# A token-and-pick table of slots from one-hot products; expert tiles gathered and scattered one by one; plain loads in the combine stage

## What was changed

The scatter to `x_slots` is replaced by an inverse table. The slot number of each of the 20 x 128 picks is split into tile and place; one-hot rows (`rows`) multiplied on TensorE with the pick's own place and number give, for every slot, the token and the pick that it holds (`of_slot`). Token rows are stored in order in `x_rows` by ScalarE's queue. The experts stage gathers each `x` tile by the table and scatters each `y` tile to `y_rows`, in order of picks, with indirect DMAs on GpSimd. The combine stage reads `y_rows` with ten plain loads. The zeroing of `x_slots` goes; only the last tiles of `y_rows` are zeroed. `combine_stage` waits for one load a tile. Constants for the table (`row_places`, `tile_bounds`, `pick_index`, `own_place`) are loaded beside the others.

```diff
@@ -31,8 +31,9 @@
 HID = 704
 TOPK = 2
 TILES = (TOKENS * TOPK + EXPERTS * (P - 1)) // P
-SLOTS = (TILES + 2) * P
 NT = -(-TOKENS // P)
+PICKS = TOPK * NT
+CHUNK_PICKS = 5
 STEPS = P // IMAGES
...
             sp.wait_ge(zero_ready, 1)
-            for slots, n in ((x_slots[0:TILES * P], TILES), (y_slots[TILES * P:], SLOTS // P - TILES)):
-                sp.dma_start(slots.rearrange("(n q) e -> q n e", q=P),
-                             zero[:].rearrange("q (a e) -> q a e", a=1).broadcast_to([P, n, E])).then_inc(emptied, 16)
-            sp.wait_ge(emptied, 32)
+            last = y_rows.rearrange("(k n q) e -> q k n e", k=TOPK, q=P)[:, :, NT - 1]
+            sp.dma_start(last, zero[:].rearrange("q (k e) -> q k e", k=1).broadcast_to([P, TOPK, E])).then_inc(emptied, 16)
...
 
         @block.gpsimd
         def _(pool):
-            pool.wait_ge(slots_ready, 2)
-            for p in range(NT):
-                for slot in (slot_hi, slot_lo):
-                    pool.indirect_dma_start(x_slots, bass.IndirectOffsetOnAxis(ap=slot[:, p:p + 1], axis=0),
-                                            xf[:, p, :], None, bounds_check=SLOTS - 1, oob_is_err=False
-                                            ).then_inc(scattered, 16)
-            pool.wait_ge(scattered, 16 * 2 * NT)
+            pool.wait_ge(places_ready, 1)
+            pool.wait_ge(x_out, 16 * NT)
+            for t in range(2):
+                gather(pool, x, x_rows, of_slot, t, x_in)
 
         @block.tensor
...
+            pe.wait_ge(values_ready, 2)
+            for c in range(PICKS):
+                pe.wait_ge(rows_ready, c // CHUNK_PICKS + 1)
+                mm = pe.matmul(ps[:, 6, 0:2 * TILES], rows[:, c], value[:, c].rearrange("q v t -> q (v t)"),
+                               start=(c == 0), stop=(c == PICKS - 1))
+            mm.then_inc(table_done, 1)
...
+            for t in range(NT):
+                act.wait_ge(xf_ready, t + 1)
+                act.dma_start(x_rows[t * P:(t + 1) * P], xf[:, t]).then_inc(x_out, 16)
             act.wait_ge(chain, 2)
             act.activation(pb[:], lg[:], ACT.Exp).then_inc(e_ready, 1)
...
+            def per_pick(ap, n):
+                return ap.rearrange("q (c a) -> q c a", a=1).broadcast_to([P, PICKS, n])
+
+            def per_tile(ap, n):
+                return ap.rearrange("q (a t) -> q a t", a=1).broadcast_to([P, PICKS, n])
+
+            slot = slots[:].rearrange("q k p -> q (k p)")
+            then(dve.tensor_tensor(past[:], per_pick(slot, TILES + 1), per_tile(bounds[:], TILES + 1), ALU.is_ge))
+            then(dve.tensor_reduce(tile_of[:], past[:], AX.X, ALU.add))
+            then(dve.scalar_tensor_tensor(out=in_tile[:], in0=tile_of[:], scalar=-float(P), in1=slot, op0=ALU.mult, op1=ALU.add))
+            then(dve.tensor_tensor(inside[:], past[:, :, 0:TILES], past[:, :, 1:TILES + 1], ALU.subtract))
+            dve.tensor_scalar(value[:, :, 0], inside[:], own_place[:, 0:1], None, ALU.mult).then_inc(values_ready, 1)
+            dve.tensor_tensor(value[:, :, 1], inside[:], per_pick(pick[:], TILES), ALU.mult).then_inc(values_ready, 1)
+            for c in range(0, PICKS, CHUNK_PICKS):
+                some = in_tile[:, c:c + CHUNK_PICKS].rearrange("q (c a) -> q c a", a=1).broadcast_to([P, CHUNK_PICKS, P])
+                dve.tensor_tensor(rows[:, c:c + CHUNK_PICKS], some,
+                                  place[:].rearrange("q (a x) -> q a x", a=1).broadcast_to([P, CHUNK_PICKS, P]), ALU.is_equal
+                                  ).then_inc(rows_ready, 1)
...
+            dve.wait_ge(table_done, 1)
+            then(dve.tensor_copy(table[:].rearrange("q v t -> q (v t)"), ps[:, 6, 0:2 * TILES]))
+            then(dve.scalar_tensor_tensor(out=packed[:], in0=table[:, 1], scalar=float(P), in1=table[:, 0], op0=ALU.mult, op1=ALU.add))
+            then(dve.tensor_scalar(empty[:], table[:, 1], 0.0, float(2 * PICKS * P), ALU.is_equal, ALU.mult))
+            then(dve.tensor_scalar(wrap[:], table[:, 1], NT + 1.0, float(-NT * P), ALU.is_ge, ALU.mult))
+            then(dve.scalar_tensor_tensor(out=places[:, 1], in0=packed[:], scalar=-float(P), in1=empty[:], op0=ALU.add, op1=ALU.add))
+            then(dve.scalar_tensor_tensor(out=packed[:], in0=packed[:], scalar=-float(P), in1=wrap[:], op0=ALU.add, op1=ALU.add))
+            then(dve.tensor_scalar(places[:, 0], packed[:], 0.0, None, ALU.max))
+            dve.tensor_copy(of_slot[:], places[:]).then_inc(places_ready, 1)
+            for f, w in ((hi, w_hi), (lo, w_lo)):
+                then(dve.tensor_tensor(t0[:], pos[:], each(f), ALU.is_equal))
+                then(dve.tensor_tensor(t0[:], t0[:], comb[:], ALU.mult))
+                then(dve.tensor_reduce(w[:], t0[:], AX.X, ALU.add))
...
+def gather(pool, x, x_rows, of_slot, t, x_in):
+
+    pool.indirect_dma_start(x[:, t % 2], None, x_rows, bass.IndirectOffsetOnAxis(ap=of_slot[:, 0, t:t + 1], axis=0),
+                            bounds_check=NT * P - 1, oob_is_err=False).then_inc(x_in[t % 2], 16)
...
+def experts_stage(nc, ps, wg, wu, wd, w_in, wd_in, tile_expert, of_slot, x, x_in, x_rows, y_rows, ident):
...
+        @block.gpsimd
+        def _(pool):
+            for t in range(TILES):
+                if t + 2 < TILES:
+                    pool.wait_ge(xt_done, t + 1)
+                    gather(pool, x, x_rows, of_slot, t + 2, x_in)
+                pool.wait_ge(y_ready, t + 1)
+                pool.indirect_dma_start(y_rows, bass.IndirectOffsetOnAxis(ap=of_slot[:, 1, t:t + 1], axis=0), y[:, t % 2], None,
+                                        bounds_check=PICKS * P - 1, oob_is_err=False).then_inc(y_out[t % 2], 16)
             for s in range(2):
-                sp.dma_start(x[:, s], tile(x_slots, s)).then_inc(x_in[s], 16)
-
-            def cycle(c, s, loop):
-                if loop or c + 2 < TILES:
-                    sp.wait_ge(xt_done, c + 1)
-                    sp.dma_start(x[:, s], tile(x_slots, c + 2)).then_inc(x_in[s], 16)
-                if loop or c >= 1:
-                    sp.wait_ge(y_ready, c)
-                    sp.dma_start(tile(y_slots, c - 1), y[:, 1 - s]).then_inc(y_out[1 - s], 16)
-
-            cycles(sp, cycle)
-            for s in range(2):
-                sp.wait_ge(y_out[s], 16 * (TILES // 2))
+                pool.wait_ge(y_out[s], 16 * (TILES // 2))
...
-def combine_stage(nc, r, slot_hi, slot_lo, w_hi, w_lo, y_slots, out):
+def combine_stage(nc, r, w_hi, w_lo, y_rows, out):
...
-        y = m.sb("y_rows", [P, 2, NT, E])
+        y = m.sb("y_picks", [P, NT, TOPK, E])
...
-        @block.gpsimd
-        def _(pool):
-            for t in range(NT):
-                for k, slot in enumerate((slot_hi, slot_lo)):
-                    pool.indirect_dma_start(y[:, k, t], None, y_slots,
-                                            bass.IndirectOffsetOnAxis(ap=slot[:, t:t + 1], axis=0),
-                                            bounds_check=SLOTS - 1, oob_is_err=False).then_inc(y_in[t], 16)
-
         @block.vector
         def _(dve):
             for t in range(NT):
-                dve.wait_ge(y_in[t], 32)
+                dve.wait_ge(y_in[t], 16)
                 for k, w in enumerate((w_hi, w_lo)):
                     if k:
                         dve.wait_ge(added[0], t + 1)
-                    dve.scalar_tensor_tensor(out=r[:, t], in0=y[:, k, t], scalar=w[:, t:t + 1],
+                    dve.scalar_tensor_tensor(out=r[:, t], in0=y[:, t, k], scalar=w[:, t:t + 1],
                                              in1=r[:, t], op0=ALU.mult, op1=ALU.add).then_inc(added[k], 1)
 
         @block.sync
         def _(sp):
+            for t in range(NT):
+                sp.dma_start(y[:, t], y_rows.rearrange("(k n q) e -> n q k e", k=TOPK, q=P)[t]).then_inc(y_in[t], 16)
```

More of the change, by code:

```diff
@@ L679, in ring, with cell_output_stage @@
             step(2 * i + s, s, False)
-def cell_output_stage(nc, ps, o, o_in, h_all, xh_all, xnT, ident, wo, g1, w_in, x_slots, y_slots):
+def cell_output_stage(nc, ps, o, o_in, h_all, xh_all, xnT, ident, wo, g1, w_in, y_rows):
     RING = 4
@@ L710, in _ @@
             sp.wait_ge(zero_ready, 1)
-            for slots, n in ((x_slots[0:TILES * P], TILES), (y_slots[TILES * P:], SLOTS // P - TILES)):
-                sp.dma_start(slots.rearrange("(n q) e -> q n e", q=P),
-                             zero[:].rearrange("q (a e) -> q a e", a=1).broadcast_to([P, n, E])).then_inc(emptied, 16)
-            sp.wait_ge(emptied, 32)
+            last = y_rows.rearrange("(k n q) e -> q k n e", k=TOPK, q=P)[:, :, NT - 1]
+            sp.dma_start(last, zero[:].rearrange("q (k e) -> q k e", k=1).broadcast_to([P, TOPK, E])).then_inc(emptied, 16)
+            sp.wait_ge(emptied, 16)
         @block.scalar
@@ L1129, in _, with router_stage @@
                 dve.tensor_tensor(h_all[:, i], xh_all[:, i], h_all[:, i], ALU.add).then_inc(r_ready, 1)
-def router_stage(nc, d, ps, hh, const, c_in, wg, wu, wd, w_in, wd_in, slot_hi, slot_lo, w_hi, w_lo,
```

(68 more changed lines are left out.)

## The program it belongs to

```python
def _moe(x, w_router, wg, wu, wd):
    xf = x.reshape(-1, E)
    probs = jax.nn.softmax(xf @ w_router, axis=-1)
    topw, topi = jax.lax.top_k(probs, TOP_K)              # TOP_K = 2, NUM_EXPERTS = 8
    topw = topw / jnp.sum(topw, axis=-1, keepdims=True)
    combine = jnp.sum(jax.nn.one_hot(topi, NUM_EXPERTS, dtype=xf.dtype) * topw[..., None], axis=1)
    g = jax.nn.silu(jnp.einsum('td,xdh->txh', xf, wg))    # HIDDEN = 704
    u = jnp.einsum('td,xdh->txh', xf, wu)
    eo = jnp.einsum('txh,xhd->txd', g * u, wd)
    return jnp.einsum('txd,tx->td', eo, combine)
```

## Where the time went without the edit

| | |
|---|---|
| time, median of 3 runs | 855.11 us (853.31 to 861.0) |
| profiled execution, its own time | 860.79 us |
| span of the profile | 859.0 us |
| TensorE busy | 645.4 us (75%) |
| VectorE busy | 361.1 us (42%) |
| GpSimd busy | 356.4 us (41%) |
| chain that ended last: gather instructions of the combine stage, and issue time between them | 1.4% and 1.4% of the span |
| idle of GpSimd before its combine gathers | 240.7 us |
| zeroing of `x_slots`, one DMA of 3328 KB, issue to landing | 11.8 us |
| load of one expert tile / store of its result, 128 KB, issue to landing | 2.0 / 1.7 us |
| VectorE operation on 128x80 / 128x208 / 128x352 elements | 0.24 / 0.38 / 0.53 us |
| load of all down weights, 6144 KB, issue to landing | 33.8 us |

### One profiled run, no edit

How to read it: one execution, slowest core, us unless ns; L and a number is a source line. 1 busy time by engine, 2 the same in 40 slices (tenths; PEclk the granted TensorE clock), 3 DMA queues, 4 the chain that set the end, 5 groups by cost and what they waited for, 6 DMA issues and landing times. The chain is left out here.

```text
span 859.0 us, 13403 instructions
## 1 busy us (share of the span) xinstructions
PE 645.4 (75%) x4580; PEld 412.5 (48%) x4581; DVE 361.1 (42%) x743; ACT 289.7 (34%) x603; POOL 356.4 (41%) x338
## 2 busy tenths in 40 slices
PE   4988668668787884597788885602999999999930
PEld 4655323223333332465577764501667666666620
DVE  2677745455565563624566753530111111111113
ACT  1433525445555555600344442200222222222200
POOL 3576658778889990025665610053000000000035
PEclk9999969999999996789699997555999999999975
DMA  8364379999999954100000002992010101010014
GB/s 293 101 169 134 102 184 222 218 208 211 213 211 214 221 125 133 50 0 14 3 2 0 0 0 79 417 403 74 19 37 24 37 24 37 24 37 24 25 61 134
DMA packets 52547, 96.27 MB, mean 112 GB/s; under 512 B 17400, under 2 KB 40984, under 8 KB 47512
## 3 DMA queue, kind: packets, MB, share of 16 engines
q1 hardware_dynamic: 50584, 90.46, 39.0%
q0 software_dynamic: 1920, 5.25, 1.9%
HBM read 76.15 MB, written 18.22 MB: 110 GB/s over the span
## 5 line engine op out<-in xcount | busy, mean ns | idle before, releaser
L556 POOL TENSOR_TENSOR new_state<-beta,state 128x1024 f32<-128x1024 f32 x76 | 178.6, 2364 | 36.2 <-DMA beta<-beta_rows 25.0
L602 DVE TENSOR_TENSOR new_state<-new_state,ps 128x1024 f32<-128x1024 f32 x76 | 92.8, 1221 | 89.3 <-POOL new_state L556 47.3
L563 ACT ACTIVATE state<-new_state 128x1024 f32<-128x1024 f32 x76 | 80.3, 1057 | 104.2 <-DVE new_state L602 104.2
L1517 POOL DMA_INDIRECT y_rows<-y_slots,slot_hi x10 | 10.0, 1003 | 240.7 <-PEq L58 237.9
L1475 DVE TENSOR_TENSOR hidden<-ps,gate 128x352 f32<-128x352 f32 x52 | 27.3, 525 | 166.2 <-ACT gate L1459 166.2
L634 PE MATMUL ps<-delta,keys_turned 32*128 32x256 f32 x608 | 56.3, 437 | 35.8 <-DVE delta L597 35.3
L1419 PE MATMUL ps<-expert_wd,hiddenT 128*128 (+1 forms) x312 | 76.8, 388 | 1.0 <-ACT hiddenT L1452 1.0
L1406 PE MATMUL ps<-expert_wg,xT_tile 128*128 x208 | 72.0, 470 | 0.6 <-ACT xT_tile L1443 0.6
L1406 PE MATMUL ps<-expert_wu,xT_tile 128*128 x208 | 71.3, 466 | 0.0
L1419 PEld LDWEIGHTS ps<-expert_wd,hiddenT 128*128 128x128 f32 (+1 forms) x312 | 55.2, 190 | 15.4 <-issue 9.9
L634 PEld LDWEIGHTS ps<-delta,keys_turned 32*128 32x128 f32 x608 | 26.8, 189 | 71.7 <-issue 71.7
(11 more groups left out here) (203 smaller groups left out, 1086.6 us busy)
## 6 DMA issues: line engine op xcount, KB each, us to landing
beta<-beta_rows SPq DMA_DIRECT2D x38, 1024.0 KB, 16.0
expert_wd<-in_wd SPq DMA_DIRECT2D x1, 6144.0 KB, 33.8
expert_wg<-in_wg SPq DMA_DIRECT2D x8, 704.0 KB
expert_wu<-in_wu SPq DMA_DIRECT2D x8, 704.0 KB
beta_rows<-betas SPq DMA_DIRECT2D x40, 128.0 KB, 2.3
tok_x<-in_xT SPq DMA_DIRECT2D x10, 384.0 KB, 4.2
x_slots<-empty_slot SPq DMA_DIRECT2D x1, 3328.0 KB, 11.8
x_tile<-x_slots SPq DMA_DIRECT2D x26, 128.0 KB, 2.0
```

Source lines behind the costliest of these rows:

```text
L556: pool.tensor_tensor(Tb[a][:], beta[t % AHEAD][:, HALF * W * a:HALF * W * (a + 1)], S[a][:], ALU.mult).then_inc(t_ready[a], 1)
L563: act.activation(S[a][:], Tb[a][:], ACT.Tanh).then_inc(s_ready[a], 1)
L602: dve.tensor_tensor(tb, tb, ps[:, U:U + HALF, W * a:W * a + W], ALU.subtract).then_inc(a_ready[a], 1)
```

## A guess before measuring

The prediction took TensorE as full in the expert tiles and GpSimd's scatters and gathers as setting head and tail. Minus 9, plus 2.5, plus 5, minus 16 made minus 17.5: 837.5 us, range 826 to 849.

## On the chip

Change in run time: +1.1%.

The kernel after took 867.78 us (median of 15 runs, 861.24 to 872.87); the kernel before took 856.66 us (15 runs, 853.31 to 862.19). The ratio of the runs is 1.0112, with a 95% interval of 1.0081 to 1.0144: the change made the kernel slower by 9.6 us (6.9 to 12.3). A ratio is formed from the runs within 1.5% of their kernel's fastest and is not the quotient of the two medians, which is 1.0130 here. The forecast was 837.5 us, faster by 17.5.

A forecast was written before the change was run, and what follows sets the result against it.

The forecast's parts named there:

- 0.2 us a tile: Expert tiles: gather of tile t+3 behind scatter of tile t lands about when TensorE wants it; 5 us in all.
- the constant 2.8 us: Expert tiles: time counted from a gather's issue to its landing, within the wait from y copy to turn.
- The strongest way to a slower end: Expert tiles: scatters and gathers wait 1 us or more longer, period about 10.2, 870 us; slower by over 1% got 0.06.
- Head: minus 9, plus 2.5: Slots to first expert tile: table replaces scatters, minus 9 us; ten ScalarE stores ahead of the exponential cost 2 to 3.
- Tail: minus 16: After the experts: loads replace 20 gathers, start near 830, take about 10 us; end near 843, minus 16 us.

## Afterwards

### Why the prediction was wrong

**The outcome.** The change made the kernel slower by 9.6 us because its new order in the expert tiles costs more than the head and the tail give back. In the profiles the expert tiles became 24.8 us longer, while the stretch ahead of them became 7.6 us shorter and the stretch behind them 11.4 us. The cause is GpSimd's order: it scatters the result of a tile and only then gathers the `x` tile that TensorE turns about 5 us after that result was copied, so that y copy, scatter, gather, turn and down products form a closed chain of 9.5 us and more, where TensorE's own work for a tile is 8.55 us. With the gather moved one tile earlier in that order, and the same gathers and scatters otherwise, the experts took 228.6 us instead of 254.1 and the kernel took 840.07 us, faster than the kernel before (ratio 0.9856, 0.9786 to 0.9926).

**The step that failed: 0.2 us a tile.** The prediction laid out this very chain, compared the landing of the gather (705.5 to 706.0) with the moment at which TensorE wanted the tile (705.82), and counted 0.2 us a tile, 5 us in all; 24.8 us were measured. (Its 8.65 us a tile is one of two distances that alternate, 8.65 and 8.44; the period before is 8.55.) For the arrival this was near: in the profile after the turn came at 705.84, 4.96 us after the end of the y copy, against 4.92 before, the weight load ahead of it 0.3 us later than before. What was missed has two parts.

1. The price of a wait is not only the wait. The link from the turn to the next y copy was left as it had been. Before, TensorE never stopped between the turn of `x` and the down products, and the y copy came 3.31 us after the turn. After, it came 4.14 us after it, though the turn was hardly late. With the read of the expert number placed ahead of the wait for `x`, and nothing else changed, this fell to 3.40 us and the kernel took 848.3 us instead of 867.78. In the mean of the 23 periods the three are 3.25, 4.04 and 3.33 us. So a read that stands behind a wait, and was done ahead of time as long as that wait never held, is exposed once it holds: 0.70 us a tile. The read itself is 0.30 us of it (`TENSOR_LOAD` in the trace); the rest goes with what follows it, such as the check of its range. And since it lies within the closed chain, it delays the next gather too. In the profiles it accounts for 16.0 of the 24.8 us.
2. The landing time was taken as the constant 2.8 us. In 16 of the 23 periods of the stage's body the turn came 2.76 to 2.93 us after the issue of the gather, but in 7 of them it came 3.31 to 3.85 us after it, 5.9 us in all over 2.83 each. In a chain without slack each of these is paid in full; the mean is 3.09. The seven are not chance: in the traces of all four kernels that gather, the gathers of the same seven tiles, 6, 9, 14 and 22 to 25, counted from 0, land in 3.3 to 3.8 us, and those of all other tiles in 2.7 to 3.1 us. By the sizes of the packets of their scatters (slots that hold no pick are not written) these tiles hold 43, 42, 14, 13, 0, 0 and 0 picks of 128, and every other tile 84 or more. For such an empty slot the kernel gathers row 0 of `x_rows`, so the seven gathers read one row 85 to 128 times over. That this repetition is what makes them late is the likely cause and not shown: no run points the empty slots at different rows. In the kernel in which the gather has a period of slack the seven are as late, and its period is 8.55 throughout. The Trainium skill, DMA: Bandwidth & Descriptors, section on the anatomy of one DMA on the GpSimd path, gives about 2.0 us plus bytes over 436 GB/s, an estimate of 2.3 us for 128 KB; the trace has 2.3 to 2.4 us for the scatters that write 42 rows or more, and 2.7 us at the least for the gathers, so for gathers of 1 KB rows the measurement decides.

The strongest way to a slower end was named with the right mechanism, this loop, but with another cause in it (each scatter and gather waiting 1 us or more longer) and a size of 37 us; GpSimd's wake-up of 0.81 us was as counted.

**Head: minus 9, plus 2.5.** That is 6.5 us shorter, and 7.6 were measured. The table came out faster than counted: 20 products took 8.75 us, 0.44 each, not 0.5 to 0.6. The ten stores ahead of the exponential cost 3.9 us, not 2 to 3: issuing them took ScalarE 2.6 us past the logits, as counted, but the load of the exponential's table, 1.28 us, had run ahead of the logits before and now stood behind the stores. With the stores behind the exponential only 2.2 of these came back in the trace, because the stores then landed later than the table was ready; they share the DMA engines with 17,408 KB of expert weights. The same page of the Trainium skill, section on queues, rings and completion order, says that each DMA engine takes packets in turn from the queues that have work; the trace agrees. These are the DMA queues of the kernel after from 562 to 572 us, with packets, MB and share of 16 engines; q1 carries the down weights in packets of 48 KB, q10 the stores in packets of 1 KB:

```profile
q1 hardware_dynamic: 92, 4.47, 103.6%
q10 hardware_dynamic: 94, 0.09, 2.4%
```

Packet for packet the two are even, so in bytes the stores get a fiftieth. Six of the ten stores land only at 573.8 to 578.6 us, about when the load of the down weights does (577.4). In the median a store needed 24.6 us, against 1.7 us for one of the same size before, in the expert tiles.

**Tail: minus 16.** Measured: minus 11.4. The loads were to start 4.8 us after the last y copy and the end to come 13 us later; they started 7.45 us after it, and the end came 14.95 us later. The last scatter landed 2.8 us after the last y copy, 3.3 being counted. The 4.6 us between that and the first load were expected to be about 1.5; in the kernel before the two like changes of stage took 2.1 us (router to experts, 591.7 to 593.8) and 1.3 us (experts to combine, 826.95 to 828.22). Why this one takes longer was not tried; it is 4.6 us in all four kernels that scatter `y`. Behind the first load the prediction counted the loads as the limit, 10 us; in the trace it is VectorE's adds of 0.48 us, 18 of which follow each other from 853.03 to 861.36 us without a wait for a load.

**What stays open.** The three stretches of the profiles make 5.9 us, the ratio of the runs 9.6 (6.9 to 12.3). The profiled execution of the kernel after was shorter than its median and the other longer than its own, by 2.5 and 4.1 us. The four new constants alone, added to the kernel before, gave 1.1 us (-2.0 to +4.3), so they are not shown to be the rest; single profiled executions reach the router up to 8 us apart (544.56 to 553.23 us), and part of the 3.7 us may be only that.

### What to carry to other kernels

When two transfers are issued in order by one engine, ask of each what the one ahead of it waits for: a prefetch behind a store of a result makes the prefetch depend on that result, and double buffering is then worth one tile less than it looks. If a chain of waits closes on itself, compare its full length with the busiest engine's period, and add what the engine can no longer do ahead once it has to stop; put register reads, and loads of an activation table, in front of what may hold the engine up, not behind it. Here the indirect DMAs cost a full TensorE nothing once they had a tile of slack. Slots that hold nothing still have to be gathered from somewhere: look where their indices point.

### What the runs showed that was not expected

- One register read moved in front of a semaphore wait on TensorE was worth 0.70 us a tile: from the turn of `x` to the y copy 4.04 us and 3.33 us in the mean, the kernel 867.78 us and 848.3 us.
- Gathers of 128 rows of 1 KB landed in 2.7 to 3.1 us where at most 44 of the 128 indices named the same row, and in 3.3 to 3.8 us where 85 or more did, the same seven tiles in four traces. Three of these tiles, the last ones, hold no pick at all: the kernel computes them for nothing.
- Ten plain stores of 128 KB, issued by ScalarE ahead of its exponential, held that exponential up by 3.9 us, 1.28 of them for a table load that no longer ran ahead, and took 24.6 us in the median to land beside the weight loads: the DMA engines served one packet of 1 KB for each packet of 48 KB.
- The first plain load after the experts stage came 4.6 us after the last scatter had landed, with no engine busy and no DMA packet moving in between.
